# A macaron block with causal attention: values behind the second maxima, in some units in two halves of columns

## The chip, the cores and the metric

One core of a Trainium2 chip runs the whole block in one launch. The metric is device time in microseconds. The engines are TensorE (PE, with its weight loads as PEld), VectorE (DVE), ScalarE (ACT), GpSimd (POOL) and SyncE (SP), which only issues DMAs here. Each takes its own queue in order and waits on semaphores.

## The reference

The input x is 4 x 1024 x 128 in float32. The block is

```
x = x + 0.5 * ffn(layernorm(x))
x = x + attn(layernorm(x))
x = x + 0.5 * ffn(layernorm(x))
```

`ffn` is a mixture of 8 experts: each token goes to its top 2, with 1280 places in each expert, an up projection to 512, gelu, and a projection back. `attn` is causal self-attention with 16 heads of 8 numbers:

```
q, k, v = x @ wq.T + bq, x @ wk.T + bk, x @ wv.T + bv     (split into heads)
weights = softmax(where(causal, q @ k.T / sqrt(8), -inf))
out = (weights @ v) @ wo.T + bo
```

The change lies in the attention alone.

## The kernel before, in words

The kernel has three parts: the first ffn, a sweep over the attention, and the second ffn. The sweep has 16 steps, numbered 0 to 15 here: 4 batches (b), and in each 4 passes (g, 0 to 3) of 4 heads. In batch 3 the last step has no step after it; it is step 15.

A step works on one pass of one batch: 1024 queries against 1024 keys, causal, in 12 units. A unit is one block of 128 keys (kb) against one half of the queries: units 0 to 3 are the first half (512, 384, 256, 128 queries), units 4 to 11 the second (512 five times, then 384, 256, 128). `UNITS` and `unit_queries` give them.

For each unit TensorE (`step` in the tensor block, line 1607) issues:

- `score` for pair 0, then one of `maxima`;
- `score` for pair 1, then `values` of the unit two before (`LAG` is 2), then a second `maxima`.

A pair is two of the four heads. `score` makes scores with keys on partitions (2 matmul instructions, one per head). ScalarE turns them into exponentials in `pt` (line 1823), and in the units of `MASKED` GpSimd sets the part above the diagonal to zero (line 2252). `values` (line 1522) multiplies `pt` by v and the column of ones, four heads side by side in 32 columns of the array each, and adds into one bank over a half. As `pt` is float32, each of the four calls shows as two matmul instructions in the profile.

The softmax needs the largest score of each query in advance. `maxima` (line 1492) computes, during one step, the scores of the NEXT step with queries on partitions, and VectorE reduces them (`reduce`, line 1903). 20 such tiles are spread over the units: `M_IN_UNIT = [2, 2, 1, 1, 2, 2, 2, 2, 2, 2, 2, 0]`. Where there is one it stands behind the score of pair 0. The last step has none (`more` is false). The maxima go by GpSimd (negated, split into three bf16 parts), TensorE (transposed), ScalarE and two DMAs into extra rows of the next step's queries `qb`.

Scores and maxima share a ring of three slots of two PSUM banks, in the order in which TensorE issues them (`RING`, `slot_free`). With two maxima in a unit: the second maxima takes the slot of the unit's first score and waits until its exponential is done; the score of pair 1 waits until the reduction of the unit before's second maxima is done; the first maxima of a unit waits for the exponential of the pair 1 score of the unit before.

Behind all this a unit may have a side task of TensorE, in units 3 to 7 and 9, with work for ScalarE, VectorE and GpSimd behind it:

- pass 0: output projection of the batch before (`o_t0`, `o_t1`, `o_p0`, `o_p1` in units 3 to 6);
- pass 1: transposes and projections of the next batch (`x_t0`, `x_t1`, `q0`, `q1`, `k0` in units 3 to 7, `k1` in unit 9);
- pass 2: the router of the batch before (`r_t0`, `r_t1`, `r_lg` in units 3 to 5, `r_rk` in unit 9);
- pass 3: v of the next batch (`v0`, `v1` in units 3 and 4).

Units 0, 2, 8 and 11 have short transposes of maxima or context. VectorE has norm and router sums in units 5 to 11 of pass 0, and the router's top 2 in units 6 to 11 of pass 2. There is no planner: the order is written out by these rules.

Of the kernel before, what the change touches and what calls it, by code (L numbers as in the profile page):

```python
# [5 lines left out]
def macaron_block_kernel(nc, x, wq, bq, wk, bk, wv, bv, wo, bo, gate_w, c_fc, fc_bias, c_proj, proj_bias, out):  # L6
# [43 lines left out]
    VW = 32  # L50
# [4 lines left out]
    SECOND = T // 2  # L55
# [6 lines left out]
    MASKED = [u for u in range(NU) if UNITS[u][1] * P >= UNITS[u][0] * HALF]  # L62
# [31 lines left out]
    SLOT = {use: i % 3 for i, use in enumerate(RING)}  # L94
    NS = 2 * NU

    def slot_before(entry, more):


        for old in reversed(RING[:RING.index(entry)]):  # L100
            if SLOT[old] == SLOT[entry] and (more or old[0] == "score"):
                return old, True
        return [old for old in RING if SLOT[old] == SLOT[entry]][-1], False

    LAG = 2
    PTS = LAG + 2
# [49 lines left out]
    with whole:  # L156
# [5 lines left out]
        def sem(name):  # L162
            return whole.enter_context(nc.semaphore(name))
# [547 lines left out]
        with ExitStack() as part:  # L711
# [399 lines left out]
            def _(pe):  # L1111
# [114 lines left out]
                with nc.tensor.Fori(1, E // 2 - 1) as h:  # L1226
# [14 lines left out]
        m_full, m_done, s_full, e_done, masked, pv_done, o_done, c_full, c_evac, parts_ok, v_copied = (  # L1241
            sem(n) for n in ("m_full", "m_done", "s_full", "e_done", "masked", "pv_done", "o_done", "c_full", "c_evac",
                             "parts_ok", "v_copied"))
# [19 lines left out]
        with ExitStack() as part:  # L1263
# [4 lines left out]
            pt = [sba(f"pt{i}", [P, HS, 512]) for i in range(PTS)]  # L1268
            v_all = sba("v_all", [P, B * T, NH, DH + 1])
            vs = [sba(f"vs{i}", [P, T, HS, VW]) for i in range(2)]  # L1270
# [22 lines left out]
            ring, o_bank, c_bank = two_banks[0:3], bank[6], bank[7]  # L1293
# [28 lines left out]
            def is_last(b, g):  # L1322
                return b == B - 1 and g == NG - 1
# [149 lines left out]
            def _(pe):  # L1473
                def slot_free(entry, n, more, first):

                    (kind, k), same = slot_before(entry, more)
                    if not same and first:
                        pe.wait_ge(m_done, max(m for m in range(NM) if m % 3 == SLOT[entry]) + 1)
                    elif kind == "score":
                        wait(pe, e_done, NS * (n if same else n - 1) + k + 1)  # L1480
                    else:
                        wait(pe, m_done, NM * (n + 1 if same else n) + k + 1)
# [11 lines left out]
                def maxima(g, b, m, slot):  # L1494

                    par = g % 2
                    hf, pair, segs, _, _, diag = MUNITS[m]
                    if m == 0 and (b, g) != (0, 0):
                        pe.wait_ge(qa_ld[par], LOADS * (uses_of(b, g) - (par == 0)))
                        pe.wait_ge(kp_ld[g], LOADS * (b + (g > 0)))  # L1500
                    at = 0
                    for j, (qt, kb, blocks) in enumerate(segs):
                        for s in range(2):
                            rows_s = slice(64 * s, 64 * s + (64 if diag else KS))
                            i = nc.tensor.matmul(ring[slot][:, s, at:at + blocks * P],  # L1505
                                                 qa[par][rows_s, pair, qt * P:(qt + 1) * P],
                                                 kp[g][rows_s, pair, kb * P:(kb + blocks) * P],
                                                 start=not diag or j == 0, stop=not diag)
                        at += blocks * P
                    if diag:  # L1510
                        for s in range(2):
                            for j in range(0, P, STEP):
                                to = ring[slot][j:j + STEP, s, :].rearrange("p (t k) -> p t k", k=P)[:, :, j:j + STEP]
                                i = nc.tensor.matmul(to, identb[j:j + STEP, j:j + STEP], causal[j:j + STEP, :, j:j + STEP],
                                                     start=False, stop=True)
                    i.then_inc(m_full, 1)

                def uses_of(b, g):

                    return 2 * b + g // 2 + 1  # L1520

                def values(par, n, u):


                    hf, kb = UNITS[u]
                    q0, w = unit_queries(u)
                    if u in (0, SECOND):
                        wait(pe, o_done, 2 * n + u // SECOND)
                        if u == 0:
                            pe.wait_ge(v_copied, n + 1)  # L1530
                    if u in MASKED:
                        pe.wait_ge(masked, len(MASKED) * n + MASKED.index(u) + 1)
                    else:
                        pe.wait_ge(e_done, NS * n + 2 * u + 2)
                    q = q0 - hf * HALF
                    for h in range(HS):
                        i = nc.tensor.matmul(o_bank[VW * h:VW * h + VW, q:q + w],  # L1537
                                             vs[par][:, kb, h, :], pt[u % PTS][:, h, 0:w],
                                             start=u in (0, SECOND), stop=u in (SECOND - 1, NU - 1))
                    i.then_inc(pv_done, 1)  # L1540

                def bank_free(use):
                    wait(pe, c_evac, use)
# [63 lines left out]
                def step(bt, g):  # L1607
                    b, at = bt.b, bt.at
                    n, par = NG * b + g, g % 2
                    more = not (bt.final and g == NG - 1)  # L1610
                    nb, ng = (b, g + 1) if g < NG - 1 else (b + 1, 0)
                    pe.wait_ge(qb_ld[par], LOADS * uses_of(b, g))
                    for u in range(NU):
                        if u in (0, SECOND):
                            pe.wait_ge(max_ld[UNITS[u][0]][par], 32 * uses_of(b, g))
                        first = bt.first and g == 0
                        m0, m1 = M_FROM[u], M_FROM[u + 1]
                        for pair in range(2):
                            slot_free(("score", 2 * u + pair), n, more, first)
                            score(par, g, n, u, pair)  # L1620
                            if pair == 1:
                                if u >= LAG:
                                    values(par, n, u - LAG)
                                elif not first:
                                    values(1 - par, n - 1, NU - LAG + u)
                            if more and m0 + pair < m1:
                                slot_free(("max", m0 + pair), n, more, first)
                                maxima(ng, nb, m0 + pair, SLOT["max", m0 + pair])
                            if is_last(b, g) and (u, pair) == (8, 0):
                                out_task({"o_p0": at["l_p0"]}, "o_p0", b)  # L1630
                        if u == 0:
                            max_rows_of(at[("max0", g)], n, 1)
                        if u == 2 and ("ctx0", g - 1) in at:
                            context(at[("ctx0", g - 1)], n - 1, 1)
                        if g == 0 and not bt.first and 3 <= u <= 6:
                            out_task(at, ("o_t0", "o_t1", "o_p0", "o_p1")[u - 3], b - 1)
                        if g == 1 and not bt.final and 3 <= u <= 7:
                            norm_task(at, ("x_t0", "x_t1", "q0", "q1", "k0")[u - 3], b + 1)
                        if g == 2 and not bt.first and 3 <= u <= 5:
                            out_task(at, ("r_t0", "r_t1", "r_lg")[u - 3], b - 1)  # L1640
                        if g == 3 and not bt.final and 3 <= u <= 4:
                            norm_task(at, ("v0", "v1")[u - 3], b + 1)
                        if u == U_MA and more:
                            max_rows_of(at[("max1", g + 1)], n + 1, 0)
                        if u == 9 and g == 1 and not bt.final:
                            norm_task(at, "k1", b + 1)
                        if u == 9 and g == 2 and not bt.first:
                            out_task(at, "r_rk", b - 1)
                        if u == NU - 1 and not is_last(b, g):
                            context(at[("ctx1", g)], n, 0)  # L1650
                        if is_last(b, g) and u == 6:
                            context(at[("ctx0", g)], n, 0)
                        if is_last(b, g) and u == 7:
                            out_task({"o_t0": at["l_t0"]}, "o_t0", b)
# [754 lines left out]
```

## Time and profile before

| | us |
|---|---|
| median of 3 runs | 1035.97 |
| runs, lowest and highest | 1031.82, 1037.62 |
| the profiled execution | 1038.4 |
| its span | 1036.6 |
| busy: PE, DVE, ACT, POOL | 831.8, 601.5, 523.4, 489.6 |
| `reduce`, line 1903, 320 instructions | 348.5 |
| exponentials, line 1823, 384 | 300.4 |
| `values`, line 1537, 1536 | 176.6 |
| `score`, line 1489, 768 | 132.6 |
| `maxima`, line 1505, 1152 | 126.4 |
| mean granted TensorE clock, share of full speed | 0.890 |

Busy times of one engine in groups can overlap. The sweep runs from 289.55 us to about 813 us of the span. A time in brackets in a timeline row is how long the engine had been idle before that instruction, and what released it.

### The profile page before, as it was taken

Reading aid. Unit: us, or ns where it says so; the run is one execution under the profiler, and the core shown is the slowest. Engines: PE = TensorE matmul, PEld = TensorE weight load, DVE = VectorE, ACT = ScalarE, POOL = GpSimd, SP = SyncE. Lnnn points to the kernel's source line nnn. Section 1 sums busy time; section 2 is a strip of 40 time slices with the busy share of each in tenths; the row PEclk is TensorE's granted clock in tenths of the full one; section 3 lists DMA queues with packets and bytes.
Section 4 is the critical chain, followed back from the end, with each engine's and each line's share of the span. In section 5 each row is a group of like instructions: output and inputs, shape, how many; then the busy total and the mean of one; then the engine's idle time right before and its main releaser. Section 6 shows DMA issues by size and latency. Waiting matters only on the chain. (4 is left out here: it accounts for less than half of the span.)

```text
span 1036.6 us, 18080 instructions
## 1 busy us (share of the span) xinstructions
PE 831.8 (80%) x6599; PEld 446.5 (43%) x6599; DVE 601.5 (58%) x1237; ACT 523.4 (50%) x841; POOL 489.6 (47%) x686
## 2 busy tenths in 40 slices
PE   8569999944668988888978899878887618999990
PEld 7437878742212223332333323323232316787770
DVE  7931211124767788888787977878775423334235
ACT  6323343442237776777556786566766303433330
POOL 5047455325652662646467522562224651545453
PEclk9769999986657999999799999999899758999995
DMA  7115575621451262341524224323202124423236
GB/s 204 73 26 153 148 217 145 192 63 51 130 162 66 53 189 48 89 144 43 174 76 105 99 53 152 85 65 106 53 18 79 53 63 149 130 79 97 78 136 228
DMA packets 96185, 110.81 MB, mean 107 GB/s; under 512 B 12279, under 2 KB 68763, under 8 KB 96104
## 3 DMA queue, kind: packets, MB, share of 16 engines
q1 hardware_dynamic: 84752, 88.86, 29.1%
q0 software_dynamic: 9216, 17.98, 6.8%
q10 hardware_dynamic: 2136, 2.91, 0.8%
q8 instruction: 49, 0.80, 0.3%
q14 instruction: 32, 0.26, 0.1%
HBM read 57.86 MB, written 52.89 MB: 107 GB/s over the span
## 5 line engine op out<-in xcount | busy, mean ns | idle before, releaser
L1903 DVE TENSOR_REDUCE m_blk<-banks 128x8 f32<-128x1024 f32 (+1 forms) x320 | 348.5, 1114 | 79.7 <-PE banks L1505 67.1
L1823 ACT ACTIVATE pt<-banks 128x1024 f32<-128x1024 f32 (+3 forms) x384 | 300.4, 811 | 145.1 <-PE banks L1489 142.7
L1537 PE MATMUL banks<-pt,vs 128*32 128x512 f32 (+3 forms) x1536 | 176.6, 534 | 7.2 <-POOL pt L2252 3.8
L1489 PE MATMUL banks<-qb,kp 64*128 64x512 bf16 (+3 forms) x768 | 132.6, 351 | 53.7 <-DVE m_blk L1903 45.2
L2252 POOL TENSOR_SCALAR_AFFINE_SELECT pt<-pt 128x512 f32<-128x512 f32 x128 | 81.6, 637 | 192.1 <-ACT pt L1823 191.7
L1505 PE MATMUL banks<-kp,qa 64*128 64x128 bf16 (+4 forms) x1152 | 126.4, 294 | 19.6 <-ACT pt L1823 11.6
L849 POOL DMA_INDIRECT xe<-xn_rows,slot_tok x80 | 79.9, 999 | 94.4 <-PE banks L1190 37.2
L675 POOL DMA_INDIRECT y_tab<-ys,ids x70 | 68.0, 972 | 81.5 <-DVE ys L635 64.5
L1106 ACT ACTIVATE he<-banks,b_up 128x512 f32<-128x512 f32 (+1 forms) x96 | 57.9, 616 | 89.9 <-PE banks L1190 89.5
L1505 PEld LDWEIGHTS banks<-kp,qa 48*128 48x128 bf16 (+1 forms) x1152 | 46.2, 99 | 130.3 <-ACT pt L1823 92.7
L585 ACT ACTIVATE hT<-banks,bfc 128x512 f32<-128x512 f32 (+1 forms) x96 | 56.3, 615 | 84.9 <-DVE bfc L607 48.8
L1489 PEld LDWEIGHTS banks<-qb,kp 64*128 64x128 bf16 x768 | 36.1, 95 | 134.5 <-DVE m_blk L1903 89.5
L1190 PE MATMUL banks<-xeT,w_up 128*128 128x512 f32 (+1 forms) x192 | 76.3, 548 | 2.3 <-DVE xeT L1018 2.3
L1200 PEld LDWEIGHTS banks<-w_dn,he 128*128 128x128 f32 x640 | 73.9, 192 | 3.8 <-issue 3.8
L1200 PE MATMUL banks<-w_dn,he 128*128 128x128 f32 x640 | 75.2, 275 | 0.0
L632 DVE TENSOR_TENSOR ys<-banks,early_b 128x512 f32<-128x512 f32 (+1 forms) x24 | 14.5, 603 | 88.7 <-PE banks L543 88.7
L1027 DVE TENSOR_TENSOR ye<-banks,b_dn 128x512 f32<-128x512 f32 (+1 forms) x24 | 14.5, 603 | 83.2 <-PE banks L1200 83.2
L1537 PEld LDWEIGHTS banks<-pt,vs 128*32 128x32 f32 x1536 | 31.3, 111 | 54.1 <-issue 31.9
L404 POOL DMA_INDIRECT bucket<-rows,row_ix x48 | 47.4, 988 | 13.8 <-issue 13.8
L1190 PEld LDWEIGHTS banks<-xeT,w_up 128*128 128x128 f32 x192 | 37.2, 202 | 29.7 <-issue 24.2
L2265 POOL DMA_INDIRECT gy<-y_slots,y_row x32 | 32.6, 1018 | 36.0 <-POOLq L711 26.7
L1018 DVE COPY xeT<-banks 128x512 f32<-128x512 f32 (+1 forms) x24 | 14.3, 597 | 46.7 <-PE banks L1181 46.7
(344 smaller groups left out, 1128.8 us busy)
## 6 DMA issues: line engine op xcount, KB each, us to landing
bucket<-zero SPq DMA_DIRECT2D x16, 660.0 KB
qb<-q_stack SPq DMA_DIRECT2D x32, 192.0 KB, 3.5
qa<-q_stack SPq DMA_DIRECT2D x30, 192.0 KB, 3.3
kp<-k_stack SPq DMA_DIRECT2D x30, 192.0 KB, 4.2
q_stack<-qp SPq DMA_DIRECT2D x18, 256.0 KB
k_stack<-kq SPq DMA_DIRECT2D x18, 256.0 KB
y_slots<-ye SPq DMA_DIRECT2D x16, 256.0 KB, 2.5
mid<-x SPq DMA_DIRECT2D x8, 512.0 KB, 3.6
```

What stands on the lines that cost most here:

```text
L585: nc.scalar.activation(hT[par][:, b, 0:n * P], h_bank[b][:, 0:n * P], ACT.Gelu, bias=bfc[q][:, b:b + 1]).then_inc(h_done, 1)
L675: nc.gpsimd.indirect_dma_start(table[:, :], bass.IndirectOffsetOnAxis(ap=ids[q][:, t:t + 1], axis=0), ys[q][:, t, :], None, bounds_check=r ...
L849: nc.gpsimd.indirect_dma_start(xe[q][:, t, :], None, xn_rows[:, :], bass.IndirectOffsetOnAxis(ap=slot_tok[:, e * CT + t:e * CT + t + 1], a ...
L1106: nc.scalar.activation(he[par][:, b, 0:n * P], h_bank[b][:, 0:n * P], ACT.Gelu, bias=b_up[q][:, b:b + 1]).then_inc(up_done, 1)
L1190: nc.tensor.matmul(h_bank[b][:, 0:n * P], w_up[q][:, b * P:(b + 1) * P], xeT[q][:, t0 * P:(t0 + n) * P], start=True, stop=True).then_inc(u ...
L1200: i = nc.tensor.matmul(y_bank[par][:, t * P:(t + 1) * P], he[par][:, b, t * P:(t + 1) * P], w_dn[q][:, b, :], start=b == 0, stop=b == FB - 1)
L1489: i = nc.tensor.matmul(ring[SLOT["score", 2 * u + pair]][:, s, 0:w], kp[g][rows_s, pair, kb * P:(kb + 1) * P], qb[par][rows_s, pair, q0:q0 ...
L1505: i = nc.tensor.matmul(ring[slot][:, s, at:at + blocks * P], qa[par][rows_s, pair, qt * P:(qt + 1) * P], kp[g][rows_s, pair, kb * P:(kb + ...
L1537: i = nc.tensor.matmul(o_bank[VW * h:VW * h + VW, q:q + w], vs[par][:, kb, h, :], pt[u % PTS][:, h, 0:w], start=u in (0, SECOND), stop=u i ...
L1823: nc.scalar.activation(pt[u % PTS][:, 2 * pair:2 * pair + 2, 0:w], ring[SLOT["score", 2 * u + pair]][:, :, 0:w], ACT.Exp, scale=SCALE).the ...
L1903: nc.vector.tensor_reduce(dst, ring[slot][:, :, 0:blocks * P].rearrange("p s (j k) -> p s j k", k=P), AX.X, ALU.max).then_inc(m_done, 1)
L2252: nc.gpsimd.affine_select(out=v, in_=v, compare_op=ALU.is_ge, fill=0.0, base=0, pattern=[[0, HS], [1, P]], channel_multiplier=-1).then_inc ...
```

## The change

`values` gets a parameter `half`. Without it the function is as before. With 0 or 1 it works on the first or second half of the unit's columns; half 0 has the waits, half 1 the semaphore increment. In `step`, `values` moves behind the second `maxima`. In the units of `IN_HALVES` (if there are maxima in this step) half 0 stands behind the first `maxima` and half 1 behind the second.

```diff
-                def values(par, n, u):
+                def values(par, n, u, half=None):
                     hf, kb = UNITS[u]
                     q0, w = unit_queries(u)
-                    if u in (0, SECOND):
+                    c0, c1 = (0, w) if half is None else (half * w // 2, (half + 1) * w // 2)
+                    if half == 1:
+                        pass
+                    elif u in (0, SECOND):
                         wait(pe, o_done, 2 * n + u // SECOND)
                         if u == 0:
                             pe.wait_ge(v_copied, n + 1)
-                    if u in MASKED:
+                    if half == 1:
+                        pass
+                    elif u in MASKED:
                         pe.wait_ge(masked, len(MASKED) * n + MASKED.index(u) + 1)
                     else:
                         pe.wait_ge(e_done, NS * n + 2 * u + 2)
                     q = q0 - hf * HALF
                     for h in range(HS):
-                        i = nc.tensor.matmul(o_bank[VW * h:VW * h + VW, q:q + w],
-                                             vs[par][:, kb, h, :], pt[u % PTS][:, h, 0:w],
+                        i = nc.tensor.matmul(o_bank[VW * h:VW * h + VW, q + c0:q + c1],
+                                             vs[par][:, kb, h, :], pt[u % PTS][:, h, c0:c1],
                                              start=u in (0, SECOND), stop=u in (SECOND - 1, NU - 1))
-                    i.then_inc(pv_done, 1)
+                    if half != 0:
+                        i.then_inc(pv_done, 1)
...
+                    IN_HALVES = {0: (7, 8, 9, 10), 1: (8, 10), 2: (7, 8, 10), 3: (7, 8, 9, 10)}[g]
                     for u in range(NU):
...
                             slot_free(("score", 2 * u + pair), n, more, first)
                             score(par, g, n, u, pair)
-                            if pair == 1:
+                            if more and m0 + pair < m1:
+                                slot_free(("max", m0 + pair), n, more, first)
+                                maxima(ng, nb, m0 + pair, SLOT["max", m0 + pair])
+                            if u in IN_HALVES and more:
+                                values(par, n, u - LAG, pair)
+                            elif pair == 1:
                                 if u >= LAG:
                                     values(par, n, u - LAG)
                                 elif not first:
                                     values(1 - par, n - 1, NU - LAG + u)
-                            if more and m0 + pair < m1:
-                                slot_free(("max", m0 + pair), n, more, first)
-                                maxima(ng, nb, m0 + pair, SLOT["max", m0 + pair])
```

## Rows read from the trace of the kernel before

**Rows 1.** Windows of steps 6, 9, 10; busy by engine, PEclk, DMA share; sum of 16.
```profile
489.81:525.41 35.60, 32.85 (x300) 11.69 (x300) 27.14 (x46) 21.01 (x31) 15.74 (x28) 0.81 0.48 139
...
589.24:625.68 36.44, 31.54 (x276) 10.54 (x276) 28.48 (x46) 29.06 (x50) 14.00 (x26) 0.91 0.22 50
625.68:659.55 33.87, 29.00 (x299) 11.02 (x298) 26.96 (x46) 21.12 (x31) 7.60 (x19) 0.95 0.45 130
...
sum 523.35, PE 444.41 PEld 156.08 DVE 399.79 ACT 358.38 POOL 249.69; mean PE 27.78 PEld 9.75 DVE 24.99 ACT 22.40 POOL 15.61
```

**Rows 2.** Waits, whole span: waiting engine and line, releaser: total us, times, longest.
```profile
PE banks L1489 <- DVE m_blk L1903: 45.2, 95, 1.1
...
PE banks L1505 <- ACT pt L1823: 11.6, 32, 1.2
```

**Rows 3.** Timeline, step 3: from unit 7's second score to unit 8's (start, length).
```profile
412.07 0.39 PE L1489 MATMUL banks<-qb,kp 64*128 64x512 bf16 x2 [0.89 <-DVE m_blk L1903]
...
412.39 1.07 PE L1537 MATMUL banks<-pt,vs 128*32 128x512 f32 x8
...
413.39 0.39 PE L1505 MATMUL banks<-kp,qa 48*128 48x512 bf16 x2
...
413.62 0.38 PE L1489 MATMUL banks<-qb,kp 64*128 64x512 bf16 x2
...
413.82 2.09 DVE L1903 TENSOR_REDUCE m_blk<-banks 128x8 f32<-128x1024 f32 x2 [0.67 <-PE banks L1505]
413.84 0.33 PE L1505 MATMUL banks<-kp,qa 48*128 48x384 bf16 x2
414.10 1.02 ACT L1823 ACTIVATE pt<-banks 128x1024 f32<-128x1024 f32 x1 [0.57 <-PE banks L1489]
...
415.11 0.39 PE L1489 MATMUL banks<-qb,kp 64*128 64x512 bf16 x2 [0.94 <-DVE m_blk L1903]
```

**Rows 4.** Timeline, same step: first scores of units 9, 10 and 11.
```profile
416.86 0.34 PE L1489 MATMUL banks<-qb,kp 64*128 64x384 bf16 x2
...
419.26 0.28 PE L1489 MATMUL banks<-qb,kp 64*128 64x256 bf16 x2
...
422.24 0.29 PE L1489 MATMUL banks<-qb,kp 64*128 64x128 bf16 x4
```

**Rows 5.** Timeline, step 3, unit 4: first score, second maxima, `v1`, next score.
```profile
402.78 0.39 PE L1489 MATMUL banks<-qb,kp 64*128 64x512 bf16 x2
...
404.35 0.39 PE L1505 MATMUL banks<-kp,qa 48*128 48x512 bf16 x2 [0.18 <-ACT pt L1823]
404.67 1.16 PE L1571 MATMUL banks<-wvT,xnT 128*128 128x128 f32 x8
...
405.76 0.39 PE L1489 MATMUL banks<-qb,kp 64*128 64x512 bf16 x2
```

**Rows 6.** Timeline, step 9, unit 6: first score to the next unit's.
```profile
607.71 0.39 PE L1489 MATMUL banks<-qb,kp 64*128 64x512 bf16 x2
...
608.87 1.95 ACT L1823 ACTIVATE pt<-banks 128x1024 f32<-128x1024 f32 x2
...
610.03 0.39 PE L1505 MATMUL banks<-kp,qa 48*128 48x512 bf16 x2
610.35 1.13 PE L1564 MATMUL banks<-xnT,wqT 128*128 128x512 f32 x2
611.40 0.39 PE L1489 MATMUL banks<-qb,kp 64*128 64x512 bf16 x2
```

**Rows 7.** Timeline of TensorE, step 15: values of 256 columns, and the scores behind.
```profile
796.80 0.64 PE L1537 MATMUL banks<-pt,vs 128*32 128x256 f32 x8
797.37 0.85 PE L1489 MATMUL banks<-qb,kp 64*128 64x512 bf16 x4
```

**Rows 8.** Timelines: step 7, values of unit 3; step 14, second reduction of unit 6.
```profile
541.83 0.43 PE L1537 MATMUL banks<-pt,vs 128*32 128x128 f32 x8 [1.56 <-POOL pt L2252]
...
774.37 1.22 DVE L1903 TENSOR_REDUCE m_blk<-banks 128x8 f32<-128x1024 f32 x1 [1.61 <-PE banks L1505]
```

## The prediction

> **What bounds the kernel now.** I read the windows by step first, then the waits, then the timeline of single units. The sweep is sixteen steps of twelve units; the windows put 523.35 us there, with TensorE busy 444.41 and VectorE 399.79 [rows 1]. Neither is full, so the order of waits decides. Of the waits that held a matmul, scores waiting for a VectorE maximum hold most, 45.2 us in 95 waits; maxima waiting for ScalarE hold 11.6 us in 32 [rows 2]. The rest of the work, before and after the sweep, is not touched.
>
> I write S0, M0, S1, M1 for the two scores and two maxima of a unit, V for the values of two units earlier, E0 and R1 for the exponential of S0 and the reduction of M1. The ring has three slots, so M1 waits for E0 of its own unit, and S1 for R1 of the unit before.
>
> The plain unit [rows 3] shows one loop. S1 at 412.07, V at 412.39 (0.32 later), M1 at 413.39 (V holds 1.00), R1 ends in time for the next S1 at 415.11, which had waited 0.94 for VectorE; VectorE itself had idled 0.67 for M1. Period 3.04 = 0.32 + 1.00 + about 1.65 from M1 to the end of R1, with some 0.07 of handover. E0 plays no part: S0 at 413.62, E0 from 414.10 for 1.02, so done 1.50 after S0, 1.58 with the handover, while M1 comes behind V anyway.
>
> **The change part by part.**
>
> *Values behind M1.* In the nine units with two maxima (0, 1, 4 to 10), M1 now comes before V. TensorE takes its queue in order, and M1 stands there until E0 is done; V, the side task and the next S0 are queued behind it. Before, the time from S0 to E0's end was filled with V. So, for a unit of 512 columns with a side task T:
> before: max(0.76 + V, 1.58) + 0.32 + T, or the VectorE loop of 3.04 if that is longer;
> after: 1.58 + 0.32 + V + T.
> 0.76 is two scores and M0 (S0 to V in the plain unit). The first form is seen in unit 4 of a pass 3 step [rows 5]: score 402.78, M1 at 404.35 after a wait of 0.18 for ScalarE (1.57), task 404.67 (0.32), next score 405.76 (1.09): 2.98. After, V of 256 columns no longer lies under E0: 0.57 more, as 796.80 to 797.37 shows V(256) holding the queue [rows 7].
>
> V per width: 512 columns 1.00, 256 columns 0.57 [rows 3, 7], so 0.14 fixed and 0.215 per 128 columns: 384 takes 0.79, 128 takes 0.36.
>
> Three prices follow. A plain unit with V(512) goes from 3.04 to 2.90, a gain of 0.14. Units with a task lose min(V, 0.82): 0.57 in unit 4, about 0.3 in unit 5, 0.82 in unit 6. Where ScalarE starts E0 late the loss is larger: in unit 6 of a pass 1 step [rows 6] S0 is at 607.71, E0 only at 608.87 (behind the copy of q's first part and the copy of o), so E0 ends near 609.85; M1 at 610.03, task 610.35, next S0 611.40 (3.69). After: M1 at 2.22 (E0's end and 0.08), + 0.32 + 1.00 + 1.05 = 4.59, 0.90 more. Unit 7 of that pass has the same form and k0 behind it: 1.0 more.
>
> Bounds for one of these units: 0 if another engine sets the next S0 anyway, V whole (1.00) if nothing does. I take the formula, since rows 5 and 6 have M1 within 0.2 of E0's end and its successors follow without a wait.
>
> *Two halves.* Units 7 to 10 of passes 0 and 3, 8 and 10 of pass 1, 7, 8 and 10 of pass 2: 48 units in the fifteen steps that have maxima (the last has none and is as before). Each issues 4 matmul calls more, 8 weight loads and 8 matmul instructions in the profile's count. A half of V(512) is 0.57, so the split adds 0.14, and one more switch of shape 0.10 (a score before V holds 0.32, before a maximum 0.23 [rows 3]). The first half lies under E0: S0 0.22, M0 0.32, half 0.57, S1 0.22 give 1.33, below 1.58. So only the second half is behind M1: 1.58 + 0.32 + 0.57 = 2.47. VectorE needs 2.4 (two reductions of some 1.2) and does not bind. Against 3.04 that is -0.57 for unit 7. Unit 8 took 3.24 [rows 3, 4] and gets 0.1 less for its narrower M1, 0.2 more for a transpose: 2.58, -0.66. Unit 9 took 2.40 (416.86 to 419.26), comes to 2.25 by TensorE's sum: -0.15. Unit 10 took 2.98 (to 422.24) and comes to 2.76: -0.22 [rows 4]. Unit 9 unhalved, as in pass 2: +0.2. The first half also takes over the wait for POOL's mask (values of unit 8, in unit 10), ahead of S1 now, with S1, M1 and E1 queued behind it. The nearest row has V held 1.56 by a mask [rows 8], so 0 to 1.56 for each of 15; I take 0, since the mask follows exponentials two units old.
>
> *Units 0 and 1* lose V(256) 0.57 and V(128) 0.36 behind M1 less what the ring's other waits hide: between 0 and 0.93; I take 0.40 in the eight steps where M1 of unit 0 already waits on ScalarE and VectorE is free, and 0.1 or less where VectorE is still in the router or the norm.
>
> **The Trainium skill** (TensorE: Matmul & The Clock Gate, Step-by-step: what each phase is for) says that TensorE may pull weight loads ahead, while matmuls stay in program order. The row that bears on it is M1 at 404.35: its maxima waited and the task behind started 0.32 after it. This rule speaks against the change. By it the sum is the one below; were V free to overtake the waiting M1, the losses would go and the faster rival's time would stand.
>
> **Sum by step** (change in us):
> pass 1 with all tasks (steps 1, 5, 9): unit 4 +0.57, 5 +0.3, 6 +0.9, 7 +1.0, 8 +0.6 (E0 late, half V behind it), 9 +0.2, 10 +0.1: +3.7 each, +11.0;
> pass 0 (steps 4, 8): +0.4, +0.57, +0.3 up to unit 5, then VectorE with its sums and adds is the bound and takes up the 0.82 of unit 6 and the gains of units 7 to 10 alike: +1.3 each, +2.6; step 12 lacks that VectorE work: 0.4 + 0.57 + 0.3 + 0.82 + 0.44 (unit 7, caught up before) - 0.6 - 0.15 - 0.22 = +1.6;
> pass 2 with the router (6, 10, 14): +0.4, +0.57, +0.35, +0.2 and about -1.0 in units 6 to 8, where R1 waited 1.61 for an M1 behind a slow V [rows 8]: +0.5 each, +1.5;
> pass 3: step 3 +0.4 + 0.57 + 0.22 + 0.10 - 0.57 - 0.66 - 0.15 - 0.22 = -0.3; steps 7 and 11 -1.5 each, since VectorE covers units 0 and 1 and V, which waited 1.56 for POOL's mask [rows 8], no longer holds M1;
> steps without tasks (2, 13): -0.3 each; step 0, most of it at the lower clock: -1.0.
> Total 11.0 + 2.6 + 1.6 + 1.5 - 3.3 - 0.6 - 1.0 = +11.8 us. Of this the losses are some 25, the gains some 13.
>
> The profiled execution took 1038.4 us (span 1036.6 and 1.8 around it); with +11.8 it would take 1050.2. It lies 2.4 above the median of 1035.97, so for the median I say 1048.
>
> **Rivals.**
> *Faster.* The E0 wait is hidden: other chains (VectorE in pass 0, ScalarE's queue in pass 1) set the next S0 in the task units, and only the shorter VectorE loop is left. For: 45.2 us of scores waiting on VectorE [rows 2] is what the change attacks, against only 11.6 us of maxima on ScalarE. Against: those 11.6 are small only because V covers them. Price: the gains alone, -13, so 1023. It decides from the point where E0 ends before S0 + 0.66 in a unit of 512 columns, or where S0 comes late by as much as V.
> *No change.* Half the losses are absorbed, mostly pass 1's, where VectorE and POOL also work on q and k: 25/2 - 13, about 0: 1036.
> *Clock.* Step 6 had a granted clock of 0.81 and took 35.60 [rows 1], 1.7 above step 10's 33.87 with the same tasks. The new idle time before M1 (0.9 of 2.9 in a plain unit, 1.5 of 4.6 in pass 1) could bring such stretches between 2.4 and 1.2 GHz into six more steps: +11 on top, with part of the loss in V doubling, 1061. Against: plain units have TensorE idle about a third of the time now and keep full clock.
> *It doesn't do what it says*: V in halves without effect, because S0 already covers E0. Then 2.90 stands for 2.47 and 48 units give back up to 0.4 each: +17 more at most; I count this with the clock case.
>
> **How the numbers follow.** Forecast 0.50, at 1048 with own range 1041 to 1056; faster 0.25; no change 0.15; clock and halves without effect 0.10. The range 1026 to 1058 leaves out the lower half of the faster case and most of the last one. A measurement of this kernel can tell about 0.5% (5.2 us) from no change: slower 0.60, same 0.15, faster 0.25.
>
> **What would show it.** Maxima (line 1505) waiting for ScalarE rise from 11.6 us to over 40; scores waiting for VectorE fall from 45.2 to under 25. Step 9 grows from 36.4 to about 40, step 3 stays at 30.2. Units 7 and 8 of pass 3 last 2.5 and 2.6, unit 6 of step 9 4.6 and unit 6 of step 8 4.0. If pass 1 steps don't grow, the forecast falls; if units 7 and 8 of pass 3 stay at 3, the halves' reason falls.

## The result, and the profile after

The changed kernel takes 1049.78 us (median of 9 runs, 1041.79 to 1056.84), the kernel before 1035.97 (9 runs, 1027.17 to 1039.86). The ratio is 1.0147, with a 95% interval of 1.011 to 1.0185: slower, by 13.8 us between the medians. The forecast was 1048, slower.

The profiled execution of the changed kernel was its slowest, 1056.84 (span 1055.1). So its sweep shows 19.8 us more than the sweep of before. The two profiled executions lie 7.1 and 2.4 us above their medians, so some 5 of the 19.8 is the choice of execution.

The windows of steps 6, 9 and 10 answer to [rows 1]: time, busy time of PE, PEld, DVE, ACT and POOL, granted clock, DMA share, GB/s.

```profile
504.05:538.60 34.55, 30.10 (x324) 12.12 (x324) 27.32 (x46) 21.29 (x31) 15.75 (x28) 0.90 0.50 144
...
602.72:643.96 41.24, 32.84 (x291) 10.67 (x291) 28.27 (x44) 29.35 (x51) 13.86 (x25) 0.88 0.17 43
643.96:678.52 34.56, 30.11 (x324) 12.07 (x324) 27.32 (x46) 21.30 (x31) 7.63 (x20) 0.90 0.44 128
...
sum 543.15, PE 453.85 PEld 164.62 DVE 404.75 ACT 359.60 POOL 249.67; mean PE 28.37 PEld 10.29 DVE 25.30 ACT 22.48 POOL 15.60
```

Step 9 went from 36.44 to 41.24, step 10 only from 33.87 to 34.56. The sum grew by 19.8, TensorE's busy time in it by 9.4. So half of the new time is waiting; the other half is busy time, which a lower clock lengthens as well. By the granted clock, 98.5 us of this sweep lie at the lower level (1.2 GHz), in 17 stretches, against 75.3 us in 11 before.

The waits answer to [rows 2]:

```profile
PE banks L1505 <- ACT pt L1833: 63.2, 83, 1.8
...
PE banks L1489 <- DVE m_blk L1913: 9.3, 22, 1.1
```

Scores waiting for VectorE fell from 45.2 us to 9.3. Maxima waiting for ScalarE rose from 11.6 to 63.2. The change removed the wait that it attacks and made a larger one.

A halved unit, unit 7 of step 3, from its first score to that of unit 8 (timeline, start and length). It answers to [rows 3], which had 3.04.

```profile
419.50 0.39 PE L1489 MATMUL banks<-qb,kp 64*128 64x512 bf16 x2
419.73 0.38 PE L1505 MATMUL banks<-kp,qa 48*128 48x512 bf16 x2
419.99 2.07 ACT L1833 ACTIVATE pt<-banks 128x1024 f32<-128x1024 f32 x2 [0.95 <-PE banks L1489]
420.04 0.64 PE L1542 MATMUL banks<-pt,vs 128*32 128x256 f32 x8
...
420.61 0.39 PE L1489 MATMUL banks<-qb,kp 64*128 64x512 bf16 x2
421.07 0.39 PE L1505 MATMUL banks<-kp,qa 48*128 48x512 bf16 x2
421.39 0.64 PE L1542 MATMUL banks<-pt,vs 128*32 128x256 f32 x8
421.96 0.39 PE L1489 MATMUL banks<-qb,kp 64*128 64x512 bf16 x2
```

The first half of the values lies under the exponential (420.04 to 420.61). The second maxima come 1.57 after the first score, the second half 0.32 later, and it holds the queue for 0.57: 2.46 in all. The rest of that step, against [rows 4]:

```profile
424.54 0.34 PE L1489 MATMUL banks<-qb,kp 64*128 64x384 bf16 x2
...
426.68 0.28 PE L1489 MATMUL banks<-qb,kp 64*128 64x256 bf16 x2
...
429.14 0.29 PE L1489 MATMUL banks<-qb,kp 64*128 64x128 bf16 x4
```

Unit 8 takes 2.58 (421.96 to 424.54), unit 9 2.14, unit 10 2.46. They took 3.24, 2.40 and 2.98 before.

And the unit that pays, unit 6 of step 9, against [rows 6]:

```profile
621.78 0.39 PE L1489 MATMUL banks<-qb,kp 64*128 64x512 bf16 x2
...
622.93 1.95 ACT L1833 ACTIVATE pt<-banks 128x1024 f32<-128x1024 f32 x2
...
624.02 0.39 PE L1505 MATMUL banks<-kp,qa 48*128 48x512 bf16 x2 [1.42 <-ACT pt L1833]
624.34 1.07 PE L1542 MATMUL banks<-pt,vs 128*32 128x512 f32 x8
625.34 1.13 PE L1570 MATMUL banks<-xnT,wqT 128*128 128x512 f32 x2
626.40 0.39 PE L1489 MATMUL banks<-qb,kp 64*128 64x512 bf16 x2
```

TensorE stands for 1.42 before the second maxima, with values, the projection and the next score queued behind. The unit takes 4.62 in place of 3.69.

Where the 19.8 us of the profiled sweeps lie (steps by their first scores, as in the windows):

| steps | forecast | measured |
|---|---|---|
| pass 1 with tasks: 1, 5, 9 | +11.0 | +5.3, +4.9, +4.8 = +14.9 |
| pass 0: 0, 4, 8, 12 | +3.2 | -0.1, +2.5, +1.2, +1.1 = +4.7 |
| pass 2: 2, 6, 10, 14 | +1.2 | +1.3, -1.1, +0.7, +2.0 = +2.9 |
| pass 3: 3, 7, 11 | -3.3 | +1.6, -0.9, -0.9 = -0.2 |
| 13 (pass 1, no tasks) | -0.3 | -2.5 |
| 15 | 0 | 0 |

### The profile page after: what moved, and what is told of

It is laid out like the page before. It is cut to its first block and busy times, and to the rows that moved or that the text cites. A ratio compares the mean times of both kernels' runs of the same rounds, so it can differ in the third digit from the quotient of the medians.

```text
span 1055.1 us, 18848 instructions
## 1 busy us (share of the span) xinstructions
PE 841.3 (80%) x6983; PEld 455.2 (43%) x6983; DVE 606.5 (57%) x1237; ACT 524.6 (50%) x841; POOL 489.4 (46%) x686
## 5 line engine op out<-in xcount | busy, mean ns | idle before, releaser
L1542 PE MATMUL banks<-pt,vs 128*32 128x256 f32 (+3 forms) x1920 | 191.6, 474 | 3.9 <-POOL pt L2262 2.1
L1505 PE MATMUL banks<-kp,qa 64*128 64x128 bf16 (+4 forms) x1152 | 128.4, 297 | 69.0 <-ACT pt L1833 63.2
L1190 PE MATMUL banks<-xeT,w_up 128*128 128x512 f32 (+1 forms) x192 | 75.3, 543 | 2.3 <-DVE xeT L1018 2.3
L1542 PEld LDWEIGHTS banks<-pt,vs 128*32 128x32 f32 x1920 | 39.2, 111 | 56.0 <-issue 41.9
```

Of the source, the lines that this page charges most:

```text
L1190: nc.tensor.matmul(h_bank[b][:, 0:n * P], w_up[q][:, b * P:(b + 1) * P], xeT[q][:, t0 * P:(t0 + n) * P], start=True, stop=True).then_inc(u ...
L1505: i = nc.tensor.matmul(ring[slot][:, s, at:at + blocks * P], qa[par][rows_s, pair, qt * P:(qt + 1) * P], kp[g][rows_s, pair, kb * P:(kb + ...
L1542: i = nc.tensor.matmul(o_bank[VW * h:VW * h + VW, q + c0:q + c1], vs[par][:, kb, h, :], pt[u % PTS][:, h, c0:c1], start=u in (0, SECOND), ...
```

## Experiments

Eight kernels were timed beside the kernel before (median 1035.61 in the first four experiments, 1035.53 in the last four), with 5 to 12 executions each. The theory: the second maxima wait for the exponential of their unit's first score, and what is queued behind them pays. Rivals: the halves cost the time, or VectorE, ScalarE or the clock does.

**1. The old order in every unit that isn't halved.** The values stand ahead of the second maxima again, except in the 48 halved units.

```diff
+                            halved = u in IN_HALVES and more
+                            ahead = not halved
+                            if ahead and pair == 1:
+                                if u >= LAG:
+                                    values(par, n, u - LAG)
+                                elif not first:
+                                    values(1 - par, n - 1, NU - LAG + u)
                             if more and m0 + pair < m1:
...
-                            if u in IN_HALVES and more:
+                            if halved:
                                 values(par, n, u - LAG, pair)
-                            elif pair == 1:
+                            elif pair == 1 and not ahead:
```

> The changed kernel with values ahead of the second maxima again in every unit that isn't halved; the 48 halved units stay. Theory (second maxima wait for the exponential of their unit's first score, and values, side task and next score are queued behind them; the losses are all in unhalved units): the losses go and the gains of the halved units stay, so 13 us under the kernel before, near 1023 (1018 to 1030). Step 9 back from 41.2 to 36 or 37, unit 6 of it from 4.62 to 3.7; units 7 and 8 of step 3 still 2.5 and 2.6. Rival (the halves themselves, with their 384 more matmuls, cost the time): it stays near 1048.

Measured: 1025.8 us, ratio to before 0.9902 (0.9869 to 0.9935). Unit 6 of step 9 is at 3.70 again, and units 7 and 8 of step 3 last 2.62 and 2.58. Its waits:

```profile
PE banks L1489 <- DVE m_blk L1920: 27.5, 66, 1.6
PE banks L1505 <- ACT pt L1840: 13.8, 34, 1.3
```

So the loss of the change is in the unhalved units (24 us between the two medians, where the prediction had some 25), and the halves in the old order are a gain of 10 us (it had some 13). The rival of the costly halves falls.

**2. The order alone, no halves.**

```diff
-                    IN_HALVES = {0: (7, 8, 9, 10), 1: (8, 10), 2: (7, 8, 10), 3: (7, 8, 9, 10)}[g]
+                    IN_HALVES = ()
```

> The order alone: values behind the second maxima everywhere, never in halves. Theory: a full plain unit goes from 2.47 to 2.90 (whole values of 1.00 in place of a half of 0.57 behind the maxima), over 48 units less those that VectorE bounds: 10 to 18 us over the changed kernel, 1060 to 1067. Rival (the halves cost the time): at or under the kernel before, 1036 or less.

Measured: 1057.23 us, 1.0231 (1.0193 to 1.027), 7.5 over the changed kernel, less than the 10 to 18 expected. The units are as expected: in step 3, units 7 to 10 last 2.89, 3.00, 2.57 and 2.58, against 2.46, 2.58, 2.14 and 2.46. But pass 0 gives only 0.7 a step where VectorE has its sums (32.41 in step 4, against 31.73 in the changed kernel's step 8, both at full clock; step 12, without them, goes from 31.00 to 32.41). And unit 9 of steps 5 and 9 goes the other way, from 5.28 to 3.63, since the clock doesn't fall there (below). The profiled execution is the fastest of this kernel's six (1050.4), that of the changed kernel the slowest of its nine.

**3 and 4. A shorter exponential, in both kernels.** The exponential of each unit's first score covers half its columns. The rest is left out and holds ones, so these two kernels don't compute the block; they only show what the length of this exponential is worth.

```diff
-                            nc.scalar.activation(pt[u % PTS][:, 2 * pair:2 * pair + 2, 0:w],
-                                                 ring[SLOT["score", 2 * u + pair]][:, :, 0:w], ACT.Exp,
+                            we = w // 2 if pair == 0 else w
+                            nc.scalar.activation(pt[u % PTS][:, 2 * pair:2 * pair + 2, 0:we],
+                                                 ring[SLOT["score", 2 * u + pair]][:, :, 0:we], ACT.Exp,
...
+                for t_ in pt:
+                    nc.scalar.copy(t_[:, 0:2, :].rearrange("p h (t k) -> p (h t) k", k=P),
+                                   onesb[:, None, :].broadcast_to([P, 8, P]))
                 take_max(pro_at[("max1", 0)], 0, 0)
```

> The changed kernel with the exponential of the first score of each unit over only the first half of its columns; the other half of those two heads is left out (it holds ones from before the sweep, four short copies). Theory: E0 is 0.43 us shorter at 512 columns, and what stands behind the second maxima in units 0, 1, 4, 5, 6 comes sooner by that, in halved units by 0.1 only, as VectorE's 2.4 comes next: 20 to 33 us under the changed kernel. Rival (the wait on ScalarE is not what holds these units; the changed kernel loses to the split, to the clock or to VectorE): no more than the same edit takes off the kernel before.

> The same shortened exponential in the kernel before (the same half left out). Theory: values cover E0 there in units of 512 columns, so only units 0, 4 and 5 (the 11.6 us in which maxima waited for ScalarE) can gain: 5 to 12 us under the kernel before. Rival (ScalarE's total time bounds both kernels alike): as much as in the changed kernel, 20 us or more.

Measured: changed kernel 1012.78 (0.9793, 0.9762 to 0.9824), 37.0 less; kernel before 1016.25 (0.9829, 0.9798 to 0.9859), 19.4 less. The same shortening is worth twice as much behind the changed order. Both gains are larger than expected, and part of both is clock: in the profiled sweeps the changed kernel has 43.9 us at the lower level in place of 98.5, the kernel before 43.5 in place of 75.3. Two steps with a granted clock of 1.00 in all four profiles show the exponential alone:

| step | before | with the short exponential | changed | with the short exponential |
|---|---|---|---|---|
| 8 | 30.55 | 29.74 | 31.73 | 29.61 |
| 12 | 29.94 | 29.13 | 31.00 | 28.78 |

So it gives 0.8 a step in the old order and 2.1 or 2.2 in the new one. Step 9's timeline shows the difference by unit. Changed kernel, unit 7:

```profile
597.10 0.39 PE L1489 MATMUL banks<-qb,kp 64*128 64x512 bf16 x2
...
598.30 1.51 ACT L1834 ACTIVATE pt<-banks 128x512 f32<-128x512 f32 x2
...
598.96 0.39 PE L1505 MATMUL banks<-kp,qa 48*128 48x512 bf16 x2 [1.03 <-ACT pt L1834]
...
601.33 0.39 PE L1489 MATMUL banks<-qb,kp 64*128 64x512 bf16 x2
```

4.23, where the changed kernel had 4.65: all of the 0.42 by which the exponential is shorter. Unit 6 likewise goes from 4.62 to 4.20. The rival, as much in both kernels, falls. Kernel before, unit 6:

```profile
589.62 0.39 PE L1489 MATMUL banks<-qb,kp 64*128 64x512 bf16 x2
...
590.94 1.06 PE L1537 MATMUL banks<-pt,vs 128*32 128x512 f32 x8 [0.50 <-ACT o_sb L1764]
591.94 0.39 PE L1505 MATMUL banks<-kp,qa 48*128 48x512 bf16 x2
...
593.32 0.39 PE L1489 MATMUL banks<-qb,kp 64*128 64x512 bf16 x2
```

3.70, as with the full exponential. There the values start only when ScalarE has copied the context of the first half (`o_sb`; they waited 0.50 for it here, 0.49 in the kernel before), and they hold the queue for 1.00, so the maxima come 2.32 after the first score in both. I had missed what else the short exponential gives in the kernel before. Unit 7 of pass 1 (3.66 to 3.23) and unit 8 (2.71 to 2.50) are held by the exponential there too. Step 15, which has no maxima, gives 2.7, of which 1.4 is its clock (21.58 in experiment 8, at full clock and with the full exponential). And step 6 had less of its time at the lower clock (35.60 to 31.65).

**5. The old order in pass 1 alone** (`ahead = g == 1 and not halved`, the rest as in 1).

> The changed kernel with the order of before in the unhalved units of pass 1 alone (units 0, 1, 4 to 7 and 9 of steps 1, 5, 9 and 13). Theory: these steps carried 11 of the 12 us of the net loss in the prediction's sum; units 4 to 7 lose 0.57 + 0.3 + 0.9 + 1.0 there. So 11 to 14 us under the changed kernel, 1036 to 1040; unit 6 of step 9 back from 4.62 to 3.7. Rival (the loss is spread evenly over the steps): a quarter of 14, so 1046 or more.

Measured: 1033.83 us, 0.9979 (0.995 to 1.0009), 16.0 under the changed kernel and not to be told from the kernel before. Pass 1 carried all of the net loss; the rival of an even spread falls. The 16 is 2 over the expected range; mean granted clocks differ too (0.896 over these 12 executions, 0.889 over the nine of the changed kernel).

**6. Halves in all of units 4 to 10, tasks or not** (`IN_HALVES = (4, 5, 6, 7, 8, 9, 10)`; a start flag only on the first half, a stop flag only on the second).

> The changed kernel with values in two halves in all units 4 to 10 of every step that has maxima, units with side tasks too. Theory: only the half behind the second maxima adds to the path, so unit 6 with a task lasts 1.58 + 0.32 + 0.57 + 1.09 = 3.56 in place of 3.97, and in pass 1 unit 6 goes from 4.62 to 4.2; units with 128 or 256 columns gain 0.1 to 0.2: 8 to 14 us under the changed kernel, 1036 to 1042, still not under the kernel before. Rival (halves cost more than they hide when a task stands behind): at or over the changed kernel.

Measured: 1031.59 us, 0.9965 (0.9929 to 1.0001), 18.2 under the changed kernel, more than expected. Unit 6 of pass 0 lasts 3.55 (3.56 expected, 3.97 in the changed kernel) and unit 6 of pass 1 4.20 (4.2). What came on top is in pass 1's unit 9: 3.20 in place of 5.28 in steps 5 and 9, 2.1 less, where the half behind the maxima accounts for 0.4. The price of a whole, a half and no values behind the maxima stands in a line: 3.97, 3.55, 3.16 in unit 6 of pass 0 (the last from experiment 1).

**7. The split by itself**, both halves at the old place in the kernel before.

```diff
+                            halved = u in IN_HALVES and more
                             if pair == 1:
-                                if u >= LAG:
+                                if halved:
+                                    values(par, n, u - LAG, 0)
+                                    values(par, n, u - LAG, 1)
+                                elif u >= LAG:
                                     values(par, n, u - LAG)
...
```

> The kernel before with the values of the same 48 units issued in two halves one right behind the other, at their old place ahead of the second maxima. This is the price of the split by itself. Theory: 0.14 a unit, all of it in the loop score, values, maxima, reduction: 4 to 7 us over the kernel before. Rival (the split's 384 extra weight loads and matmuls are the main cost of the change): 12 us or more over it.

Measured: 1035.41 us, 1.0009 (0.9976 to 1.0042): nothing, where 4 to 7 us were expected, and the rival's 12 us are ruled out. Both halves of unit 5's values, in the timeline of TensorE, step 3:

```profile
412.54 1.07 PE L1542 MATMUL banks<-pt,vs 128*32 128x256 f32 x16
413.55 0.39 PE L1505 MATMUL banks<-kp,qa 48*128 48x512 bf16 x2
```

16 matmul instructions of 256 columns take 1.07 and hold the queue for 1.01 (412.54 to 413.55); 8 of 512 took 1.07 and 1.00 [rows 3]. So the fixed 0.14 is not the price of a call. It is paid again only where other matmuls stand between the halves.

**8. The version that the theory points to**: values ahead of the second maxima where they aren't halved, flags as in 6, and

```diff
+                    tasks = {0: not bt.first, 1: not bt.final, 2: not bt.first, 3: True}[g]
+                    IN_HALVES = (6, 7, 8, 9, 10) if g == 3 or not tasks else {0: (7, 8, 9, 10), 1: (), 2: ()}[g]
```

> Values ahead of the second maxima in every unit that isn't halved, halves in units 6 to 10 of pass 3 and of the steps without side tasks (0, 2, 13), in 7 to 10 of pass 0, none in passes 1 and 2 with tasks. Theory: against the version with 48 halves and the order of before elsewhere (1025.8) unit 6 of pass 3 comes from 2.79 to 2.47 and unit 7 from 2.62 to 2.47, in five steps, and passes 1 and 2 are as they were: 1 to 4 us less, 1022 to 1025, under both kernels. Rival (the phase in which a unit starts makes up for it): the same 1026.

Measured: 1023.04 us, 0.9869 (0.9822 to 0.9917): under both kernels, 12.5 us less than before. Against experiment 1 (1025.8, another set of runs) the difference is within what the runs scatter. In step 11 units 6 to 8 last 2.62, 2.46 and 3.56, in experiment 1 3.03, 2.62 and 2.99: 8.64 both, so what units 6 and 7 gain is given back in unit 8 there. In step 3 0.2 of it stays (7.79 in place of 7.99). In pass 1, halving unit 8 moves 0.57 from unit 9 to unit 8 and gains nothing (2.71 and 3.55 here, 3.28 and 2.98 in experiment 1). Halving unit 6 is not shown to be worth anything in the whole.

## Why the prediction was right

- *Values behind M1.* Right, in mechanism and size. At full clock, these came out within 0.04: unit 6 of step 8 3.98 (forecast 3.99 by the formula, 4.0 in the text), unit 6 of step 9 4.62 (4.59), unit 7 4.65 (4.66), unit 4 of step 3 3.55 (3.55). Unit 6 of step 3 was under-priced, 3.02, so +0.23 where +0.10 stood. Experiments 3 and 4 show that the exponential is what M1 waits for: in the new order unit 6 of pass 1 shortens by all that the exponential does, in the old one not at all. (Unit 7 of pass 1 shortens in both.)
- *Two halves.* Units 7 and 8 of step 3: 2.46 and 2.58 (2.47, 2.58). Unit 10 was better than forecast, 2.46 against 2.76: my sum of TensorE's times for its many small groups was too high. Unit 9 was better too, 2.14 against 2.25. The split's own price was put wrongly: it is nothing by itself (experiment 7). The sum was not hurt by it, since the 0.57 of a separated half was read from a row.
- *Units 0 and 1* with unit 2: 7.07 in step 8 against 6.79, +0.3 where +0.40 stood. It lies otherwise than I had it: unit 0 +0.57, unit 2 -0.34.
- *The masks* that half 0 waits for cost nothing that shows. The page's group of the values (count, busy, mean, idle before, releaser) has 2.1 us of waiting for POOL, where 3.8 stood:

```profile
L1542 PE MATMUL banks<-pt,vs 128*32 128x256 f32 (+3 forms) x1920 | 191.6, 474 | 3.9 <-POOL pt L2262 2.1
```

- *Sum by step.* Pass 1 carries it, as said. Units 4 to 8 of each of its steps 1, 5 and 9 grew by 3.4, as forecast. Its +3.7 a step was too small by 1.1 to 1.6, and that is the clock. In step 1 it is units 0 to 2 (1.75 more), most of them at the lower level. In steps 5 and 9 it is unit 9: 5.28, forecast 3.75, and 3.62 in step 1, where it kept full clock. The windows of 1 us of the changed kernel show it, granted clock third from the right:

```profile
635.00:636.00 1.00, 0.42 (x10) 0.21 (x12) 0.84 (x1) 1.00 (x2) 1.00 (x1) 1.00 0.06 12
636.00:637.00 1.00, 1.00 (x8) 0.06 (x8) 0.96 (x1) 0.28 (x1) 0.65 (x2) 0.51 0.00 0
637.00:638.00 1.00, 1.00 (x5) 0.30 (x2) 0.00 (x0) 0.00 (x0) 0.00 (x0) 0.50 0.02 6
```

  The full clock is 2.4 GHz, 0.50 of it 1.2. Ahead of the fall TensorE had stood 1.42, 1.45, 0.83 and 0.58 for ScalarE within units 6 to 9, and 0.42 of the microsecond before was busy. Step 3 has +1.6 in place of -0.3 for the same reason: its units 0 to 2 took 9.38 against 6.78, at a granted clock of 0.89 for the step, 1.00 before. In experiment 5, with the same order in this step and a clock of 1.00, they took 7.07 and the step 29.75. It works the other way as well: step 6 has 0.90 where it had 0.81, and the -2.5 of step 13 comes with a clock of 1.00 where it had 0.90.
- *The clock in the sum.* I had put it at nothing. Steps that kept one granted clock in both orders show the order alone: steps 8 and 12 +1.2 and +1.1 (1.00), step 3 with experiment 5's -0.7 (1.00), steps 10 and 14 with experiment 5's -0.3 and -0.2 (0.95; forecast +0.5). I count step 4 as step 8, step 6 as step 10, 3.5 for each of steps 1, 5 and 9 (units 4 to 9 at full clock), -0.9 for 7 and 11 as measured, and -0.8 for step 2 (from experiment 2 at 1.00, less what halves give). That is an estimate of +10 for order and halves, where the sum had 11.8. For the clock: its mean was 0.889 over the nine executions of the changed kernel, and 0.893 or 0.894 over those of the kernel before that stand beside the experiments. So an execution had some 13 us more at the lower level. Step 9's unit 9 paid 1.65 for 3.4 us there, step 3's first units 2.3 for 6.8; by these the clock cost 4 to 6 us. Together the two make up the measured 13.8, as nearly as such an estimate can tell. So the mechanism was right, but that 1048 came within 2 us is in part luck. By this estimate the order cost some 2 less than the sum, and a clock that the sum left out made up for it; no run separates the two.
- *Rivals.* The faster one had 13 us under before as its price. Experiments 1 and 8 come to 10 and 12.5 once the task units are left in the old order. Its condition, that something hides the wait in the task units, isn't met. No change falls with the interval. The clock rival had +11 in six more steps. Its mechanism is there, with six stretches more at the lower level in the one profile, but by the estimate above at about half its price in the median. (Its companion, halves without effect, falls with 2.46 in unit 7; 48 times 0.4 is 19 there, not 17.)
- *The rule of the Trainium skill* (TensorE: Matmul & The Clock Gate, Step-by-step: what each phase is for), that matmuls stay in program order: the trace agrees. At 624.02 the maxima end a wait of 1.42, and the values, whose operands were two units old, start 0.32 behind them and not before.

Of what I wrote down to look for, the two waits went as forecast (maxima on ScalarE over 40: 63.2; scores on VectorE under 25: 9.3); step 9 came out over 40 (41.24), and step 3 did not stay at 30.2 (32.06, with the lower clock).

What stays open: why the clock fell in unit 9 of pass 1 in the changed kernel (twice in three steps of one profile), not in experiment 2, whose units 6 and 7 are just as long and whose waits there are no shorter. One profile of each kernel doesn't tell. The mean clocks hint that more waiting goes with a lower clock: 0.889 in the changed kernel and in experiment 2, 0.895 or 0.896 in experiments 1, 5, 6 and 8.

## What to carry to other kernels

On an engine that takes its queue in order, an instruction that doesn't wait is worth most ahead of one that does: it fills the wait. Moving it behind shortened one loop here and added up to its whole length to another (0.8 to 1.0 us in units with a task, where values hold the queue for 1.00). Write both loops down, with the task that stands behind, before choosing. A piece that is cut in two, one for each of two waits, can shorten both; measure units with side tasks apart from those without. And compare steps at the same granted clock before you put a difference down to the order.

## What the runs showed of the hardware

Matmuls in two calls of 256 columns right behind each other took as long as one call of 512, with twice the weight loads (32 columns each): 1.07 us both, 1.0009 in the whole. What costs is the change between scores or maxima and values. From a score or maxima of 512 columns it is 0.32 to values, against 0.22 or 0.23 to another score or maxima, and values of 256 columns alone hold the queue for 0.57, half of 1.00 and 0.07 more. Tile shape and number type change together there (64 x 128 or 48 x 128 in bf16 to 128 x 32 in float32), so the runs don't tell which of the two costs it.
